# A graph network of four residual layers: three masks in flight, edge counts fetched by the chunk, and tile sums by accumulating DMA in place of GpSimd

## The edit

Three buffers hold masks in place of two, and the masked maximum is written over the mask itself. In the GCN "along" stages one DMA fetches all ten count tiles of a chunk, a chunk ahead, into one of two buffers (`c_all`). There the bias is no longer added to the residual by GpSimd: two more contraction rows carry the root of the degree (high and low part) against the bias, so that the later scaling by the inverse root leaves the bias. The bias of layer 0 is put into the DRAM block where the heads' products are summed. In the heads GpSimd no longer adds tiles into `acc`: each tile goes by accumulating DMA, issued by GpSimd, to one of two DRAM blocks in turn, two in flight, and both blocks are loaded back for the column sums. Smaller pieces: the order of first tiles in a head, a wait for a head's weights by the piece, and statistics of the layer norm in three steps.

```diff
-MAX_FIRST = {0: 2, 1: 2, 2: 1, 3: 2, 4: 1, 5: 2}
+MAX_FIRST = {0: 2, 1: 2, 2: 2, 3: 1, 4: 2, 5: 1}
+MASKS = 3
+MASK_LOADS = [len(range(j, T, MASKS)) for j in range(MASKS)]
...
+        def count_tile(n, c, s, width):
+
+            return c_all[:, (n["cc"] + c) % 2, s, :] if width == BW else c_in[:, s % RING, 0:width]
 
...
-            def mask(n, i, r):
-                hold(sp, maxed, 2 * n["mp"] + 2 * i + r + 1)
-                sp.dma_start(mask_in[r][:], masks_dram[ds(2 * i + r, 1)].rearrange("t p n -> (t p) n")
-                             ).then_inc(mask_ld[r], 16)
+            def mask(n, t):
+                hold(sp, maxed, 2 * n["mp"] + max(t, 2))
+                sp.dma_start(mask_in[t % MASKS][:], masks_dram[t]).then_inc(mask_ld[t % MASKS], 16)
 
...
                     vectors(n, "L0_W2", hd)
                     for k in range(KH):
...
                     for r in range(2):
                         hold(sp, stored[r], 16 * n["c2"] + 16)
                 res = x_blocks if layer == 0 else y_dram[layer - 1]
-                hold(sp, res_ready, 2 * n["c2"])
-                last_bias = (L0_b2, L1_b, L2_b2, L3_b2)[layer]
-                sp.dma_start(bias_row[:], last_bias.rearrange("(a f) -> a f", a=1).broadcast_to([P, D])
-                             ).then_inc(bias_in, 16)
+                if layer == 2:
+                    sp.dma_start(bias_row[:], L2_b2.rearrange("(a f) -> a f", a=1).broadcast_to([P, D])).then_inc(bias_in, 16)
+                if kind == "gcn":
+                    sp.wait_ge(b2_stored, 32)
+                    sp.wait_ge(root_stored, 32)
+                    for i in range(2):
+                        sp.dma_start(h_tall[i][P:P + 2, (T - 1) * HW:(T - 1) * HW + D].bitcast(F32),
+                                     bias_dram[i, layer // 2:layer // 2 + 1, :].broadcast_to([2, D])).then_inc(bias_in, 16)
 
...
+                def chunk_of_counts(c):
+                    sp.wait_ge(p_low, n["tile"] + max(c - 1, 0) * T + RING)
+                    g = n["cc"] + c
+                    sp.dma_start(c_all[:, g % 2, :, :], C_T[:, :, c * BW:(c + 1) * BW]).then_inc(c_chunk[g % 2], 16)
+
+                def roots(c):
+                    sp.wait_ge(tile_used, n["tile"] + c * T + RING)
+                    sp.dma_start(p_tall[P:P + 2, (T - 1) % RING, 0, 0:BW].bitcast(F32), root_dram[:, c * BW:(c + 1) * BW]).then_inc(root_in, 16)
+
+                if kind == "gcn":
+                    chunk_of_counts(0)
+                    chunk_of_counts(1)
+                    residual(0)
+                    roots(0)
+                    loads = loads_at(ALONG_STEPS[kind], following, 0, 1)
+                    for c in range(NC2):
+                        if c and c + 1 < NC2:
+                            chunk_of_counts(c + 1)
+                        for s in range(T):
+                            load_weights(n, loads, following, c, s)
+                            if c and s == RING - 1:
+                                roots(c)
+                            if c and s == RING:
+                                residual(c)
+                    return
                 residual(0)
...
                 for t in range(T):
                     pool.wait_ge(ct_out, t + 1)
-                    pool.dma_start(heads_dram[t], zeros[:]).then_inc(sum_added[t % 2], 16)
+                    pool.dma_start(heads_dram[t], sum_bias[:]).then_inc(sum_added[t % 2], 16)
                 for r in range(2):
-                    pool.dma_start(y_dram[0][r], zeros[:]).then_inc(stored[r], 16)
+                    pool.dma_start(y_dram[0][r], sum_bias[:]).then_inc(stored[r], 16)
...
+            def sum_tiles_by_dma(n, c):
+
+                g, stage = n["gat"] + c * T, n["den"] + c
+
+                def landed(s):
+                    hold(pool, acc_dma[s % 2], 16 * (T // 2 * stage + s // 2 + 1))
+                    pool.sem_inc(acc_done, 1)
+
+                for s in range(T):
+                    hold(pool, p_ready, g + s + 1)
+                    if s < 2:
+                        pool.dma_start(acc_dram[s % 2], tb[:, s % RING, :]).then_inc(acc_dma[s % 2], 16)
+                    else:
+                        pool.dma_start(acc_dram[s % 2], tb[:, s % RING, :], accum_op=ALU.add).then_inc(acc_dma[s % 2], 16)
+                    if s:
+                        landed(s - 1)
+                landed(T - 1)
+                hold(pool, den_mm, stage + 1)
+                for part, at_ in zip((acc, acc_odd), acc_dram):
+                    pool.dma_start(part[:], at_).then_inc(acc_in, 16)
+                hold(pool, acc_in, 32 * stage + 32)
+
             def across(n, kind, fb, act, bias, following, eps):
+                if fb == KH:
+                    for c in range(NC1):
+                        sum_tiles_by_dma(n, c)
+                    return
                 if kind == "gat":
                     sum_tiles(n, 0)
                     with pool.Fori(1, NC1) as c:
...
                         pool.wait_ge(res_in[r], 16 * (n["c2"] + c + 1))
                         nc.gpsimd.tensor_tensor(ev[:P, 2 + r, :], ev[:P, 2 + r, :], bias_row[:],
                                                 ALU.add).then_inc(res_ready, 1)
...
                         pool.dma_start(dest[ds(2 * c + r, 1)].rearrange("t p f -> (t p) f"), ev[:P, r, :]
                                        ).then_inc(stored[r], 16)
 
...
             def masked_max(n, i, r, loaded=None, arrived=None):
                 dve.wait_ge(maxed, 2 * (n["mp"] + i) + r + 2)
                 dve.wait_ge(amax_ready, n["mp"] + i + 1)
-                hold(dve, *((mask_ld[r], 16 * (n["ml"] + i + 1)) if loaded is None else (arrived, 16)))
-                nc.vector.tensor_tensor_reduce(out=junk[:], in0=x_row[:P, :], in1=mask_in[r][:] if loaded is None else loaded, scale=1.0, scalar=NONE,
+                slot, nth = (2 * i + r) % MASKS, (2 * i + r) // MASKS
+                hold(dve, *((mask_ld[slot], 16 * (MASK_LOADS[slot] * n["ml"] + nth + 1)) if loaded is None else (arrived, 16)))
+                loaded = mask_in[slot][:] if loaded is None else loaded
+                nc.vector.tensor_tensor_reduce(out=loaded, in0=x_row[:P, :], in1=loaded, scale=1.0, scalar=NONE,
                                                op0=ALU.subtract, op1=ALU.max, accum_out=pair_max[:, r:r + 1]).then_inc(maxed, 1)
...
                 dve.wait_ge(row_ready, n["rows"])
 
-                def statistics(c, bank):
+                def joined(c, bank):
                     link = chain_from(ln_step, n["ln"] + c * ln_links(kind, eps))
                     dve.wait_ge(y_ready, 2 * (n["c2"] + c) + 1)
                     for r in range(2):
...
                             by = rden[:, r, 1:2]
                         else:
                             by = dinv[:, ds(2 * c + r, 1)]
-                        dve.wait_ge(res_ready, b + 1)
+                        if layer == 2:
+                            dve.wait_ge(res_ready, 2 * c + r + 1)
+                        else:
+                            dve.wait_ge(res_in[r], 16 * (n["c2"] + c + 1))
                         dve.wait_ge(stored[r], 16 * (n["c2"] + c) + 16)
                         dve.wait_ge(y_turned, n["y"] + (2 if layer == 3 else 2 * c + r + 1))
                         y = ev[:P, r, :]
                         nc.vector.scalar_tensor_tensor(out=halves(y), in0=ps[:P, bank + 2 * r:bank + 2 * r + 2, 0:HALF], scalar=by,
                                                        in1=halves(ev[:P, 2 + r, :]), op0=ALU.mult, op1=ALU.add
                                                        ).then_inc(agg2_read, 1)
-                    for r in range(2):
-                        dve.wait_ge(agg2_read, 2 * (n["c2"] + c) + r + 1 + 1)
-                        for j in range(2):
-                            link(nc.vector.bn_stats(stats[:, r, j, :], ev[:P, r, j * HALF:(j + 1) * HALF]))
-                        dve.sem_inc(held, 1)
-                        nc.vector.bn_aggr(mv[:, r, :], stats[:, r, :, :].rearrange("p a b -> p (a b)")).then_inc(var_ready, 1)
+
+                def statistics(c, r):
+                    link = chain_from(ln_step, n["ln"] + (c + 1) * ln_links(kind, eps) - 5 + 2 * r)
+                    dve.wait_ge(agg2_read, 2 * (n["c2"] + c) + r + 1 + 1)
...
-                hold(pe, w1_low, W1_PIECES * (hd + 1))
...
+                        if t == 0 and k % (KD // W1_PIECES) == 0:
+                            hold(pe, w1_low, W1_PIECES * hd + k // (KD // W1_PIECES) + 1)
...
+                            if fb == KH:
+                                pe.wait_ge(acc_in, 32 * (n["den"] + c + 1))
+                            else:
+                                pe.wait_ge(acc_done, n["acc"] + c * T + T + RING)
                             pe.wait_ge(r_out, n["den"] + c + 1)
                             if fb == KH:
                                 pe.wait_ge(ev_scaled, n["f1"] + c * fb + 1)
                             for j, o in enumerate(PIECES):
```

(93 more changed lines are left out.)

95 lines of the change are left out of this document (60 added, 35 removed).

## What the kernel has to compute

```python
def gat(x, src, dst, W, a_src, a_dst, b):
    h = x @ W
    e = leaky_relu((h @ a_src)[src] + (h @ a_dst)[dst], 0.2)
    e = exp(e - segment_max(e, dst)[dst])
    alpha = e / segment_sum(e, dst)[dst]
    return segment_sum(alpha[:, None] * h[src], dst) + b

def gcn(x, src, dst, W, b):
    deg = segment_sum(ones, dst)
    dinv = rsqrt(deg)
    return segment_sum((x @ W)[src] * (dinv[src] * dinv[dst])[:, None], dst) + b

x = layernorm(x + gat(elu(gat4heads(x))))
x = layernorm(x + gcn(x))
x = layernorm(x + gat(relu(gat(x))))
x = layernorm(x + gcn(relu(gcn(x))))
```

## Where the time went without the edit

| | before |
|---|---|
| median of 3 runs | 1938.31 us (1936.06 to 1941.87) |
| the profiled execution, its own time | 1946.49 us |
| its span | 1944.5 us, mean granted clock 0.976 |
| TensorE busy | 1816.2 us (93%) |
| VectorE busy | 1255.6 us (65%) |
| ScalarE busy | 774.9 us (40%) |
| GpSimd busy | 319.4 us (16%) |
| DMA, over the span | 152.54 MB, 78 GB/s |

### One profiled run, no edit

One profiled execution on the slowest core, in us unless ns is written; L12 is line 12 of the kernel. 1 busy time (PEld: TensorE's weight loads), 2 busy tenths in 40 slices (PEclk: granted clock), 3 DMA queues, 4 the chain that ended last, 5 costly groups with the idle time before them and its releaser, 6 DMA issues.

```text
span 1944.5 us, 30783 instructions
## 1 busy us (share of the span) xinstructions
PE 1816.2 (93%) x9905; PEld 1670.2 (86%) x9905; DVE 1255.6 (65%) x2272; ACT 774.9 (40%) x1487; POOL 319.4 (16%) x307
## 2 busy tenths in 40 slices
PE   6999989999999999999799999999999999999995
PEld 5887578988897898888799999699979999999994
DVE  6786659576857867695788457359815687343354
ACT  1334245444544554463345323234412454333221
POOL 1010024103310421240011102103300012000012
PEclk8999899999999999999899999999999999999997
DMA  3554211541172136112232223221102223021032
GB/s 82 155 141 119 75 42 39 116 120 31 58 137 70 39 79 148 41 49 106 96 103 88 79 68 124 68 83 55 32 13 98 60 88 114 6 72 40 7 100 95
DMA packets 105476, 152.54 MB, mean 78 GB/s; under 512 B 46373, under 2 KB 69065, under 8 KB 104587
## 3 DMA queue, kind: packets, MB, share of 16 engines
q1 hardware_dynamic: 96875, 119.61, 20.6%
q0 software_dynamic: 8480, 31.49, 7.5%
HBM read 113.34 MB, written 37.74 MB: 78 GB/s over the span
## 4 chain that ended last, share of the span: by engine, by line
PE 52%; DVE 16%; DMA 9%; issue 8%; ACT 3%; DVEq 1%; SPq 0%; ACTq 0%; POOL 0%; PEldq 0%
PE ps L2246 13%; PE ps L2307 10%; PE ps L2215 8%; PE ps L2384 8%; PE ps L2111 7%; DMA c_in<-counts_dram 6%; DVE tb L1780 4%; DMA mask_in<-masks_dram 3%; DVE tb L1773 3%; PE ps L2093 2%; DVE p_lo L1786 2%; PE ps L2173 1%; DVE junk L1686 1%; ACT p_hi L1223 1%; DVE ev L1909 1%
## 5 line engine op out<-in xcount | busy, mean ns | idle before, releaser
L2307 PE MATMUL ps<-p_hi,h_hi 125*128 125x418 f32 x840 | 281.0, 363 | 29.3 <-DVE p_lo L1786 12.0
L2307 PE MATMUL ps<-p_hi,h_lo 125*128 125x418 f32 x840 | 273.5, 354 | 0.0
L2307 PE MATMUL ps<-p_lo,h_hi 125*128 125x418 f32 x660 | 233.5, 354 | 0.0
L2384 PE MATMUL ps<-h_hi,p_hi 125*125 125x384 f32 (+1 forms) x800 | 194.3, 344 | 22.2 <-ACT p_hi L1156 9.2
L2246 PE MATMUL ps<-w_hi,ys_hi 128*125 128x384 f32 x600 | 205.2, 342 | 4.6 <-PE ps L2384 1.8
L1217 ACT ACTIVATE tb<-tb,s 125x418 f32<-125x418 f32 (+1 forms) x224 | 129.4, 586 | 191.4 <-DVE tb L1773 191.2
L2246 PE MATMUL ps<-w_lo,ys_hi 128*125 128x384 f32 x600 | 204.6, 341 | 0.0
L2246 PE MATMUL ps<-w_hi,ys_lo 128*125 128x384 f32 x600 | 204.1, 340 | 0.0
L865 POOL TENSOR_TENSOR acc<-acc,tb 125x418 f32<-125x418 f32 x135 | 166.5, 1233 | 200.5 <-DVE tb L1780 191.7
L2307 PEld LDWEIGHTS ps<-p_hi,h_hi 125*128 125x128 f32 x840 | 159.0, 189 | 45.4 <-DVE p_lo L1786 16.7
L2384 PE MATMUL ps<-h_lo,p_hi 125*125 125x384 f32 (+1 forms) x800 | 192.0, 341 | 0.0
(11 more groups left out here) (199 smaller groups left out, 3384.7 us busy)
## 6 DMA issues: line engine op xcount, KB each, us to landing
c_in<-counts_dram SPq DMA_DIRECT2D x180, 102.1 KB
mask_in<-masks_dram SPq DMA_DIRECT2D x60, 305.2 KB
ws<-in_L_gnn_W_dram SPq DMA_DIRECT2D x46, 384.0 KB, 3.5
c_in<-counts_dram SPq DMA_DIRECT2D x200, 61.0 KB
heads_dram<-add POOLq DMA_DIRECT2D x30, 375.0 KB, 5.7
y_dram<-ev POOLq DMA_DIRECT2D x30, 375.0 KB, 4.5
ev<-y_dram SPq DMA_DIRECT2D x30, 375.0 KB
ev<-in_x_dram SPq DMA_DIRECT2D x20, 375.0 KB
```

Source lines behind the costliest of these rows:

```text
L2307: last = pe.matmul(ps[:, first_bank(fb, c) + f, 0:TW], h_view((h_hi, h_lo)[a], width)[:, s, f * 128:(f + 1) * 128], (p_hi, p_lo)[b][:, s % ...
L2384: last = pe.matmul(ps[:P, bank + 2 * r + j, 0:w], (p_hi, p_lo)[a][:, s % RING, r * P:(r + 1) * P], h_view((h_hi, h_lo)[b], D)[:, s, j * HA ...
```

## Forecast, written ahead of the run

A different engine was taken to set the pace in each of three kinds of stage, TensorE being almost continuous in the heads. Counts, masks, head pieces and DMA sums gave 1938 - 23 - 7 - 7 + 20 = 1921 us, range 1890 to 1975 us.

## Timing with the edit

Slower: a run takes 3.9% more time than it did.

The changed kernel takes 2014.34 us (median; 2012.17 to 2016.68) against 1938.57 us before: slower by the ratio 1.039, interval [1.037, 1.041]. The forecast was 1921 us.

What follows compares the result with a forecast made beforehand.

Steps and rivals of the forecast that it cites:

- The heads, forecast +20 us: Twelve head chunks: DMA writes and loads take 28.4 us against 26.6 us, 1.8 us more each, about 20 us slower.
- Counts by the chunk, forecast 23 us: Two aggregations counting edges alone: counts fetched a chunk ahead leave the residual's queue, saving 2.9 us four times per stage.
- The bound of 14.2 us a chunk: Aggregations counting edges alone: a chunk should fall from 17.1 to about 14.2 us, TensorE's matmuls costing 14.18 us.
- the two more contraction rows lengthen no matmul: Aggregations counting edges alone: moving the bias add from GpSimd into two more contraction rows lengthens no matmul.
- Masks, forecast 7 us: Two score stages: with three masks in flight TensorE loses its wait for the shift columns, 7.4 us.
- The rest of the heads (earlier first tiles, a weight wait by the piece), forecast 7 us: Heads: earlier first tiles and a weight wait by the piece save perhaps 7 us, estimated from TensorE's gaps.
- little is won: Heads: removing GpSimd's 1.233 us sum of a tile frees VectorE, but TensorE is already almost continuous; no size given.
- The strongest case for slower: Heads: each write takes 5.7 us plus 0.6 us hand-over, a chunk 35.9 us, costing 112 us, ending near 2013 us.

## Review

### Why the prediction was wrong

The kernel got slower because, in the heads, the column sums of each chunk now come back through DRAM at the chunk's end, and both TensorE and VectorE wait for them: 73.4 us of waits on TensorE that the kernel before didn't have, and 129.4 us on VectorE in place of 2.5. With GpSimd's sums put back alone, and all else of the change kept, the kernel took 1915.0 us in place of 2014.3: the sums by DMA cost about 100 us (99.2 us by the profiled spans), and the rest of the change gains about 28 us (the kernel before took 1942.65 us beside these runs). With all 120 writes kept but nothing waiting for the sums it took 1909.8 us.

**The heads, forecast +20 us, measured about +100 us: the step that failed.** The forecast took ten tiles as a free-running chain of writes, "5 x 4.8 = 24 us for ten tiles, and 4.4 us for the loads: 28.4 us against 26.6 us". The prices were no bad guesses, though no row gave the hand-over or the loads' 4.4 us. The accumulating writes landed in 4.4 us (median of 96), the first, plain write to each block in 2.7 us (median of 24), and a hand-over took 0.8 us (508.01 to 508.80): by these an estimate for five writes to one block is 3.5 + 4 x 5.2 = 24.3 us. The loads took 4.1 us in one chunk (519.64 to 523.72), and about 7 us in the third chunk of the first three heads.

The error was to compare the chain's length with the chunk's, as if the chain ran beside the tiles all along. It can't: the sums must be back before TensorE multiplies the chunk's last tile, and VectorE needs them after only two tiles of the next chunk. In one chunk of the second head the last write was issued at 514.09 us and landed at 518.75, the loads were back at 523.72, the sums' sixteen matmuls ended at 526.5, and VectorE, idle for 10.00 us, went on at 526.67.

So the chunks form a loop, which that chunk's chain of waits shows: from the last tile of the chunk before (492.88) 8.4 us pass until the new chunk's fifth tile is sent off (501.29), because ScalarE, which had that tile's input from 495.51 on, first waited for the finished chunk's row of sums (498.86) and took the tile up at 499.28; 17.5 us until the last write has landed; 5.1 us until the loads are back; 2.7 us for the sums' matmuls. That makes the 33.65 us of the chunk, and the next took 35.53 us. The chain of waits closes by ScalarE's turn in this way in four chunks of the first three heads, and in two others by VectorE: the sums end, VectorE turns them into `rcol` (292.54, 729.10) and only then makes the tile whose write is next on the chain.

Leaving out the loads alone brought 68 us back; not waiting for the writes either brought another 36 us. A third write in flight brought next to nothing (2012.2 us), though a chain limited by its number of writes in flight would have gained from it.

**Part of the loss is the clock, which the sum left out.** The windows of the second head's aggregation, before and after (busy us of TensorE, its weight loads, VectorE, ScalarE, GpSimd; granted clock, DMA share, GB/s), first the kernel before:

```profile
448.00:530.80 82.80, 77.13 (x408) 72.55 (x407) 67.34 (x108) 41.64 (x77) 32.07 (x27) 0.98 0.14 38
```

and the changed kernel, the whole stretch and then three pieces of its second chunk:

```profile
458.00:567.30 109.30, 87.52 (x429) 83.36 (x428) 54.83 (x108) 40.96 (x77) 24.81 (x33) 0.86 0.54 96
...
493.00:497.00 4.00, 4.00 (x12) 3.54 (x12) 3.97 (x9) 1.09 (x2) 1.28 (x2) 0.51 0.29 44
497.00:515.00 18.00, 17.72 (x96) 17.34 (x96) 14.74 (x29) 13.11 (x24) 5.49 (x7) 1.00 0.76 120
515.00:523.80 8.80, 4.24 (x23) 3.85 (x21) 1.67 (x4) 1.65 (x3) 1.11 (x2) 1.00 0.49 108
```

Of the 26.5 us that this head's aggregation grew, TensorE was idle for 16.1 more (109.30 - 87.52 = 21.78 against 82.80 - 77.13 = 5.67) and busy for 10.4 more (87.52 - 77.13), most of it at the lower clock and the rest in eight more sum matmuls a chunk. Behind TensorE's wait for the loads (7.38 us without work, to 489.89) the granted clock is 0.51, its lower level of 1.2 GHz, and the last tile's twelve matmuls take 4.29 us where they took 2.54. Over the last tile of eight chunks, from all four heads, it was 0.50 to 0.58. The Trainium skill (TensorE: Matmul & The Clock Gate, HAM oscillation) describes this pattern, a loop that waits for a DMA in every step and starts each step at the lower clock; the trace agrees, with 0.51 behind the wait and 1.00 in the middle of the chunk.

**Counts by the chunk, forecast 23 us, measured 9.4 us: right in direction, mis-sized.** The two stages with counts by the chunk went from 82.2 to 79.9 us (layer 1) and from 98.7 to 91.6 us (layer 3). The bound of 14.2 us a chunk held in layer 3 (14.78 us). In layer 1 TensorE also transposes the chunk before, 1.28 us, and loses some 0.5 us between chunks; its 16.16 us were close to the 17.14 us that the forecast read between two releases before, and the forecast's floor had left both out. The 17.14 us were themselves too much for layer 1, whose five chunks took 82.2 us before, 16.4 us each. That the two more contraction rows lengthen no matmul held: a matmul took 342 ns on average with 127 rows and 338 to 342 ns with 125.

**Masks, forecast 7 us: right.** With three masks in flight TensorE's wait for the shift columns fell from 7.4 to 1.2 us.

**The rest of the heads (earlier first tiles, a weight wait by the piece), forecast 7 us: near.** With GpSimd's sums put back, the heads end 9.8 us earlier than before. The third mask buffer is in that figure too, and no run parts the pieces.

**VectorE freed of GpSimd's additions, "little is won": borne out.** With nobody waiting for the sums the kernel took 1909.8 us, with GpSimd's sums 1915.0 us; the intervals of their ratios (0.979 to 0.985 and 0.983 to 0.988) overlap.

**The strongest case for slower named 2013 us, near the measured 2014 us, for a reason that the runs don't show.** It supposed that each write takes 5.7 us to land and that the chain of writes alone makes a chunk of 35.9 us; the accumulating writes landed in 4.4 us, the plain ones in 2.7 us, and the chunks took 33.65 and 35.53 us because of the loop. The agreement is a coincidence.

What stays open: the runs don't part VectorE's and ScalarE's standstill from TensorE's wait, which end on the same sums; that the loop closes by the former is read from the chain of waits. A kernel that lets VectorE and ScalarE go on with tiles while they wait was not tried. Nor was one that keeps the loads and waits for nothing: that the 68 us without the loads were a wait, and not the traffic of 5 MB of loads, rests on the waits in the trace (without the loads TensorE waited 19.0 us for the sums and VectorE 58.0 us).

### What to carry to other kernels

Before work is moved from an engine to a DMA, ask who needs its last result and how soon: throughput that fits beside the stage says nothing about the latency after the last piece, which is paid once for every chunk that waits for it. Here the last 1.2 us addition on GpSimd became a write to DRAM, a hand-over and a load, some 10 us from the issue of the last write to the end of the load, twelve times. Look as well at what the waiting engine would have done next, since VectorE stopped here for 129.4 us in all with tiles still to make, and at the slower clock with which TensorE comes back.

### What the runs showed of the hardware

- DMA beside matmuls: 101 GB/s and a DMA share of 0.64 over a head's aggregation left it at 83.40 us, with nobody waiting for the sums, against 82.80 us before at 38 GB/s.
- In the changed kernel an accumulating write to DRAM took a median of 4.4 us to land for 204.1 KB and 5.8 us for 375.0 KB, a plain write of 204.1 KB 2.7 us and a load of 204.1 KB 3.0 us; the 4.1 us of the profile's page for the tiles' writes mixes 96 accumulating ones with 24 plain ones. The Trainium skill (DMA: Bandwidth & Descriptors, Anatomy of one DMA) gives a fit of about 2 us fixed plus the bytes at 436 GB/s. By that an estimate for 204.1 KB is 2.5 us; the plain write is near it, the load and above all the accumulating write are longer, and the measurement decides.
- Loads beside other transfers took longer: the second load back (204.1 KB) took 6.4 to 6.8 us in the third chunk of the first three heads, where the issue of three masks of 305.2 KB each began some 0.4 us before that of the first load, and a median of 3.1 us over all twelve. What that cost is not shown: the fourth head has no such masks, and its third chunk took as long (35.66 us).
- GpSimd's additions stretch one of VectorE's operations on the tiles: the operation that takes the larger of two rows had a mean of 774 ns with GpSimd's sums put back and 620 ns in the kernel where nobody waits and GpSimd adds nothing in the heads. It is the one that runs at the same time as an addition (in the kernel before, one such pair started at 329.36 us on GpSimd and at 329.62 us on VectorE); VectorE's other two operations on a tile differ by 7 and 23 ns. The Trainium skill (SBUF — State Buffer, Who interferes with whom) states that a VectorE instruction with two inputs in SBUF contends with a GpSimd instruction that reads SBUF; these runs agree. Here it cost little: TensorE's waits for VectorE's last operation on a tile were 15.7 us with GpSimd's sums and 7.3 us without, and the two times are 1915.0 and 1909.8 us.
